# A two-lane decoder kernel: additions of inputs and biases on GpSimd, softplus order, first scaled state, lane table

**Profiler page.** How to read it: one execution, slowest core, us unless ns; L and a number is a source line. 1 busy time by engine, 2 the same in 40 slices (tenths; PEclk the granted TensorE clock), 3 DMA queues, 4 the chain that set the end, 5 groups by cost and what they waited for, 6 DMA issues and landing times.

```text
span 1086.6 us, 13799 instructions
## 1 busy us (share of the span) xinstructions
PE 816.7 (75%) x4536; PEld 591.9 (54%) x4536; DVE 768.4 (71%) x1635; ACT 697.3 (64%) x2068; POOL 298.3 (27%) x175
## 2 busy tenths in 40 slices
PE   1769485677898788988786775766688889988882
PEld 1547244566565546566555454455556664565562
DVE  1167845777755558899989677657865556999994
ACT  1423559997667665896754357678665777796660
POOL 3021102776455401000011213437554541000000
PEclk9888696988989888999999786789988999989997
DMA  8200001221100000000100001122210000000000
GB/s 239 60 1 2 0 25 49 78 78 59 49 1 1 1 0 1 18 1 1 27 1 10 1 22 30 40 60 76 71 39 1 0 1 1 1 1 1 1 1 21
DMA packets 27250, 29.06 MB, mean 27 GB/s; under 512 B 7220, under 2 KB 17194, under 8 KB 27178
## 3 DMA queue, kind: packets, MB, share of 16 engines
q1 hardware_dynamic: 25208, 26.20, 8.3%
q10 hardware_dynamic: 1970, 1.97, 0.6%
HBM read 26.33 MB, written 1.84 MB: 26 GB/s over the span
## 4 chain that ended last, share of the span: by engine, by line
DVE 35%; PE 30%; ACT 17%; issue 6%; POOL 6%; DMA 1%; POOLq 0%; DVEq 0%; ACTq 0%
DVE mem L1786 10%; ACT mem L1310 7%; POOL mem L1846 5%; DVE mem L1610 5%; DVE mem L1769 5%; ACT mem L1354 4%; PE ps L879 2%; PE ps L984 2%; PE ps L932 2%; PE ps L1105 2%; PE ps L1058 2%; DVE x L1414 2%; PE ps L846 2%; PE ps L888 1%; PE ps L1007 1%
## 5 line engine op out<-in xcount | busy, mean ns | idle before, releaser
L1826 POOL TENSOR_TENSOR rs<-ve,minus_half 128x4 f32<-128x4 f32 (+1 forms) x56 | 88.5, 1580 | 536.0 <-DVE ve L1407 422.2
L1610 DVE TENSOR_TENSOR_SCAN mem<-mem,ps 128x1024 f32<-128x1024 f32 x64 | 145.2, 2281 | 65.1 <-PE ps L879 64.8
L1846 POOL TENSOR_TENSOR mem<-mem 128x1024 f32<-128x1024 f32 x64 | 151.7, 2379 | 141.8 <-DVE mem L1610 129.0
L1105 PE MATMUL ps<-ident,mem 128*128 128x128 f32 x1024 | 140.6, 288 | 42.3 <-DVE mem L1786 37.8
L1786 DVE SCALAR_TENSOR_TENSOR mem<-mem 128x1024 f32<-128x1024 f32 x128 | 161.0, 1281 | 14.3 <-ACT mem L1354 11.8
L1354 ACT ACTIVATE mem<-mem 128x32 f32<-128x32 f32 x768 | 167.0, 314 | 3.7 <-PE ps L1105 3.7
L1105 PEld LDWEIGHTS ps<-ident,mem 128*128 128x128 f32 x1024 | 119.1, 148 | 82.5 <-DVE mem L1786 65.1
L1136 ACT ACTIVATE mem<-ps 128x1024 f32<-128x1024 f32 (+6 forms) x128 | 94.1, 748 | 108.2 <-PE ps L1058 52.5
L1310 ACT ACTIVATE mem<-ps,mem,rs 128x77 f32<-128x77 f32 x256 | 102.3, 437 | 45.3 <-DVE mem L1663 45.3
L1240 ACT ACTIVATE mem<-mem,m_A 128x511 f32<-128x511 f32 x128 | 84.1, 711 | 48.6 <-DVE mem L1610 46.6
L879 PE MATMUL ps<-ident,mem 128*128 128x128 f32 x512 | 79.3, 307 | 42.8 <-DVE mem L1610 26.4
(11 more groups left out here) (237 smaller groups left out, 1331.1 us busy)
## 6 DMA issues: line engine op xcount, KB each, us to landing
mem<-bc_rows SPq DMA_DIRECT2D x64, 256.0 KB, 3.3
mem<-in_x_dram SPq DMA_DIRECT2D x4, 256.0 KB, 3.0
mem<-key_rows SPq DMA_DIRECT2D x2, 512.0 KB
out_dram<-x SPq DMA_DIRECT2D x4, 256.0 KB, 2.3
mem<-in_mask_BxSxS_ik_dram SPq DMA_DIRECT2D x4, 154.0 KB, 3.1
mem<-n_L_ffn_expert_down_dram SPq DMA_DIRECT2D x1, 512.0 KB
mem<-in_L_xattn_Wo_dram SPq DMA_DIRECT2D x1, 512.0 KB
mem<-in_L_xattn_Wv_dram ACTq DMA_DIRECT2D x1, 512.0 KB
```

What stands on the lines that cost most here:

```text
L1105: mm = pe.matmul(ps[:, e // 4, (e % 4) * P:(e % 4 + 1) * P], WH[s][:, (k * PH + h) % WB, e * P:(e + 1) * P], ident[:], start=(h == 0 and e ...
L1610: nc.vector.tensor_tensor_scan((HS, TU)[n % 2][s][:].rearrange(flat), dA[s][:, n % 2].rearrange(flat), dbu.rearrange(flat), 0.0, ALU.mult, ...
L1846: nc.gpsimd.tensor_tensor(HC[s][:, n % 2], (HS, TU)[n % 2][s][:], spread(CQ[s][:, n % 2, :], 1, DJ), ALU.mult)\
```

**Old kernel.**

- time, median of 3 runs: 1079.09 us (1075.49 to 1084.47)
- profiled execution: its own time, span: 1088.42 us, 1086.6 us
- granted TensorE clock, mean: 0.884
- busy PE / DVE / ACT / POOL: 816.7 / 768.4 / 697.3 / 298.3 us
- chain that ended last, by engine: DVE 35%, PE 30%, ACT 17%, issue 6%, POOL 6%

**Reference program.**

```python
x = layernorm(x + hyena(x))          # ends in  (v * streams[0]) @ w_out + b_out
x = layernorm(x + cross0(x, ctx))    # attention, then xhat * gamma + beta
x = layernorm(x + bitffn(x))         # ends in  xq @ wq + b2
x = layernorm(x + scan(x))
x = layernorm(x + cross1(x, ctx))    # ends in  einsum('bqhe,hed->bqd', o, Wo) + bo
x = layernorm(x + experts(x))

# scan
u     = silu(x @ W_in[:, :256]);  res = x @ W_in[:, 256:]
delta = softplus(u @ W_delta + b_delta)
Bm, Cm = u @ W_B, u @ W_C            # 16 states
for t in range(512):
    h = exp(delta[t] * A) * h + delta[t] * Bm[t] * u[t]
    y[t] = einsum('dn,n->d', h, Cm[t])
y = (y + u * D_param) * silu(res);  return y @ W_out
```

**Modification.** GpSimd computes X + bias into R (`biased`) for the four sublayers, with a semaphore `xb_ready`. TensorE adds R with one identity matmul in hyena and cross1; in cross0 and bitffn VectorE reads R, and neither TensorE nor ScalarE's copy into R2 takes part. In the scan, Exp and Ln of softplus are put ahead of the copies of B and C; the transposed delta*u goes to banks 0 and 1, the first DZ is scaled from there, and the copy into DUT comes after it. The table of lane runs is made anew for every engine (its strings are cut below).

```diff
--- before.py
+++ after.py
@@ -293,12 +293,12 @@
 
         TURNS = dict(
             x_loaded=16, ctx_loaded=16, mask_loaded=16, stored=16, x_ready=6, turned=14, xT_ready=9,
-            u_ready=6, conv0=2, v1_ready=1, y_ready=1, v3_ready=1, o_ready=5, var_ready=14, rstd_ready=14,
+            u_ready=6, conv0=2, v1_ready=1, y_ready=1, v3_ready=1, o_ready=4, var_ready=14, rstd_ready=14, xb_ready=4,
             s_ready=9, l_ready=9, p_ready=9, pT_ready=1, q_ready=5, qT_ready=5, h_ready=4, hpre_ready=4,
             g_ready=8, silu_u=2, silu_r=2, d_ready=2, bc_ready=2, delta_ready=2, bc_sb=2,
             bc_out=16, C_even=128, C_odd=128, dA_ready=16, dz_ready=16, dbu_done=16, scan_done=16,
-            hc_done=16, y_acc=17, yg_ready=1, k_ready=5, ksq_ready=2, kn_ready=1, kT_ready=1, v_ready=4,
-            v_sb=4, qsq_ready=4, xr_ready=1, sim_ready=4, sim_sb=4, wh_ready=32, wh_used=32, z_ready=8,
+            hc_done=16, y_acc=17, yg_ready=1, k_ready=5, ksq_ready=2, kn_ready=1, kT_ready=1, v_ready=3,
+            v_sb=3, qsq_ready=4, xr_ready=1, sim_ready=4, sim_sb=4, wh_ready=32, wh_used=32, z_ready=8,
             g_sb=8, hw_ready=4, pair_full=18, pair_free=18, aq_ready=4, own_done=26, pn_ready=8, wT_ready=12,
             asum_ready=6, softplus_step=4, kvar_ready=1, krstd_ready=1, m_sb=2, ssq_done=4,
             rd_ready=8, wT_turned=12, at_used=12)
@@ -575,31 +575,33 @@
         MEM = dict(k=14.5, kT=32.0, v=(36.5, 38.5, 42.5), stage=4.5)
 
         LANE_RUNS = dict(
-            sync=("1 1 4 4 5 1 1 1 2 1 3 1 1 1 2 7 ...
+            sync=("1 1 5 2 1 2 2 2 2 1 2 2 2 2 1 2 ...
...
 
         def in_turn(program, lane_runs):
 
@@ -720,12 +722,11 @@
                         mm = pe.transpose(PS[s][:, bank, k * P:(k + 1) * P], of[:, k, :], ident[:])
                     mm.then_inc(G("turned", s), 1)
 
-                def added(to, of, bias):
-
-                    pe.matmul(to, ident[:], of[:].rearrange("p k d -> p (k d)"), start=True, stop=False,
+                def added(s, to, turn_of):
+
+                    w.reach(G("xb_ready", s), turn_of)
+                    pe.matmul(to, ident[:], R[s][:].rearrange("p k d -> p (k d)"), start=True, stop=False,
                               skip_group_check=True)
-                    return pe.matmul(to, ident[:], spread(bias[:], 1, NB), start=False, stop=False,
-                                     skip_group_check=True)
 
                 def hyena(s, b):
                     ps = PS[s]
@@ -757,7 +758,7 @@
                     yield 3.2
                     w.reach(G("conv0", s), 2)
                     pe.wait_ge(p_late, ALL_LATE)
-                    added(ps[:, 1, :], XI[s], b_out)
+                    added(s, ps[:, 1, :], 1)
                     yield 4
                     w.next(G("v3_ready", s))
                     for k in range(NB):
@@ -788,8 +789,6 @@
                         mm = pe.matmul(ps[:, 3, k * P:(k + 1) * P], PT[s][:, k * P:(k + 1) * P], CT[s][:],
                                        start=True, stop=True)
                     mm.then_inc(G("o_ready", s), 1)
-                    yield 3.1
-                    added(ps[:, 2, :], X[s], beta).then_inc(G("o_ready", s), 1)
 
                 def bitffn(s, b):
                     ps = PS[s]
@@ -817,11 +816,8 @@
                             mm = pe.transpose(ps[:, k, :].bitcast(BF16)[:, j * P:(j + 1) * P],
                                               HQ[s][:, k, j * P:(j + 1) * P], ident_bf[:])
                         mm.then_inc(G("turned", s), 1)
-                    yield 4.5
-                    w.next(G("qT_ready", s), 2)
-                    added(ps[:, 1, :], X[s], b2).then_inc(G("v_ready", s), 1)
                     yield 5
-                    w.next(G("qT_ready", s), NB - 2)
+                    w.next(G("qT_ready", s), NB)
                     for k in range(NB):
                         for j in range(FK):
                             mm = pe.matmul(ps[:, 0, k * P:(k + 1) * P], HT[s][:, k, j, :], q2T[:, j, :],
@@ -860,19 +856,17 @@
                     mm.then_inc(G("bc_ready", s), 1)
                     yield 2.8
                     w.next(G("delta_ready", s), 2)
-                    w.next(G("bc_sb", s))
+                    w.next(G("bc_sb", s), 2)
                     for k in range(NB):
                         for j in range(DJ):
                             at = k % 2 * DI + j * P
-                            mm = pe.transpose(ps[:, 2 + k // 2, at:at + P], DU[s][:, j, k * P:(k + 1) * P], ident[:])
+                            mm = pe.transpose(ps[:, k // 2, at:at + P], DU[s][:, j, k * P:(k + 1) * P], ident[:])
                     mm.then_inc(G("turned", s), 1)
                     for n in range(NS + 1):
                         if n < NS:
                             yield (3.7, 4.0)[s] + n
                             w.next(G("dz_ready", s))
-                            if n == 0:
-                                w.next(G("xT_ready", s))
-                            else:
+                            if n >= 1:
                                 w.next(G("scan_done", s))
                             for j in range(DJ):
                                 for k in range(NB):
@@ -881,6 +875,8 @@
                             mm.then_inc(G("dbu_done", s), 1)
                         if n >= 1:
                             yield (4.2, 4.8)[s] + n
+                            if n == 1:
+                                w.next(G("xT_ready", s))
                             w.next(G("hc_done", s))
                             for k in range(NB):
                                 for j in range(DJ):
@@ -1013,7 +1009,7 @@
                     yield 10 + off
                     scores(0)
                     yield 10.5 + off
-                    added(ps[:, 3, :], X[s], a_bo)
+                    added(s, ps[:, 3, :], 4)
                     due = None
                     for u in range(2 * NB):
                         if u + 1 < 2 * NB:
@@ -1192,9 +1188,6 @@
                             yield 4
                         turned(s, HT[s][:, k].rearrange("p a b -> p (a b)"),
                                ps[:, k, :].bitcast(BF16)[:, 0:F], "qT_ready")
-                    yield 4.6
-                    w.reach(G("v_ready", s), len(GROUPS) + 1)
-                    copy(R2[s][:].rearrange("p k d -> p (k d)"), ps[:, 1, :], G("v_sb", s))
 
                 def scan(s, b):
                     ps = PS[s]
@@ -1218,17 +1211,17 @@
                                                    bias=m_bdelta[:, j:j + 1])
                         ins.then_inc(G("softplus_step", s), 1)
                     yield 2
+                    w.next(G("softplus_step", s), DJ)
+                    nc.scalar.activation(SPE[s][:], SPA[s][:], ACT.Exp, scale=-1.0).then_inc(G("softplus_step", s), 1)
+                    yield 2.2
+                    w.next(G("softplus_step", s))
+                    nc.scalar.activation(SPA[s][:], SPE[s][:], ACT.Ln, bias=1.0).then_inc(G("softplus_step", s), 1)
+                    yield 2.6
                     w.next(G("bc_ready", s))
                     copy(BCR[s][:], ps[0:2 * NS, 3, :], G("bc_sb", s))
-                    yield 2
+                    yield 2.7
                     w.next(G("bc_ready", s))
                     copy(BT[s][:].rearrange("p k n -> p (k n)"), ps[:, 0, 0:NB * NS], G("bc_sb", s))
-                    yield 2.2
-                    w.next(G("softplus_step", s), DJ)
-                    nc.scalar.activation(SPE[s][:], SPA[s][:], ACT.Exp, scale=-1.0).then_inc(G("softplus_step", s), 1)
-                    yield 2.4
-                    w.next(G("softplus_step", s))
-                    nc.scalar.activation(SPA[s][:], SPE[s][:], ACT.Ln, bias=1.0).then_inc(G("softplus_step", s), 1)
                     for n in range(NS):
                         yield 3 + n
                         if n == 0:
@@ -1242,9 +1235,16 @@
                         ins.then_inc(G("dA_ready", s), 1)
                         if n == 0:
                             yield 3.4
-                            turned(s, DUT[s][:].rearrange("p (a b) c -> p a (b c)", a=2), ps[:, 2:4, :], "xT_ready")
+                            w.next(G("turned", s))
+                            w.next(G("bc_sb", s), 2)
+                            for k in range(NB):
+                                ins = nc.scalar.activation(DZ[s][:, 0, k, :], ps[:, k // 2, k % 2 * DI:(k % 2 + 1) * DI],
+                                                           ACT.Identity, scale=BT[s][:, k, 0:1])
+                            ins.then_inc(G("dz_ready", s), 1)
+                            yield 3.5
+                            copy(DUT[s][:].rearrange("p (a b) c -> p a (b c)", a=2), ps[:, 0:2, :], G("xT_ready", s))
                             w.reach(G("xT_ready", s), XT_TURNS)
-                            w.next(G("bc_sb", s), 2)
+                            continue
                         yield 3.5 + n
```

(53 more changed lines are left out.)

**Predicted.** It took the front half of each pass as bound by lane chains across engines and the scan by GpSimd. Savings of 8 us a pass, 16 for two, plus 1 gave 1079.1 - 17 = 1062 us, 8 times in 10 between 1045 and 1079.

**Outcome.** The kernel now needs 3.2% less time.

| | before | after |
|---|---|---|
| time, median | 1081.78 us (4 runs) | 1047.24 us (1040.47 to 1050.58, 4 runs) |
| profiled execution: its own time, span | 1088.42, 1086.6 us | 1050.58, 1048.7 us |
| granted TensorE clock, mean | 0.884 | 0.885 |
| busy PE / DVE / ACT / POOL, us | 816.7 / 768.4 / 697.3 / 298.3 | 791.5 / 766.1 / 688.7 / 317.8 |

The ratio is 0.9681, 95% interval 0.9611 to 0.975: 34.5 us less. TensorE lost 25 us of work and ScalarE 9, GpSimd gained 20, VectorE is as before, and the mean clock is the same.

A forecast was written before the change was run, and what follows sets the result against it.

The forecast's parts named there:

- The scan is held by GpSimd and doesn't shorten: Scan: GpSimd's 64 products of 2.38 us set its length, so an earlier start moves all that follows; 3 of 4 us counted.
- the other side: Remade table: GpSimd's 16 additions each delay a root by 1.2 us, scan and experts lose as much; near 1092 us; slower 0.10.
- Additions, 5 us a pass and 1 us later: Front half of each pass: some 11 of 13.4 us leave the first chain, 5 us a pass counted; 1 us for later TensorE work.
- An addition on GpSimd costs 1.2 us and can be done long before it is read: Moved additions: 1.2 us estimated for 512 columns on a nearly idle GpSimd, done long before they are read.
- Softplus ahead of the copies, 3 us a pass: Scan start on ScalarE: Exp no longer waits for the B and C matmuls, about 3 us.
- First state from PSUM, 1 us a pass: Scan start: first scaled state taken from PSUM without the 1.01 us copy before it, 1 us more.

**Why the prediction was right in direction, and half the size.**

The main cause of the 34.5 us (1081.8 to 1047.2, ratio 0.9681) is the remade table of lane runs together with the start of the scan sublayer that it was made with. With all new operations in the old order the kernel took 1087.2 us beside 1084.2 for before, so the operations alone give nothing. With the new order and the old operations it took 1076.1, 8 us less. With the new order and the new start of the scan, and only the additions left on TensorE, it took 1051.0, 33 us less. The prediction had 17 us, from the operations alone. That 1047.2 still fell between its 1045 and 1079 was luck in part: the range was wide, and most of the gain came by a way that the prediction had ruled out.

- *The scan is held by GpSimd and doesn't shorten.* This is the step that failed. Its 64 products of 2.38 us are 76 us for each of the two passes, but the scans took 114 and 150 us, and GpSimd had 141.8 us of idle time ahead of them, most of it behind VectorE's scan. Under the new order the scans took 97 and 118 us. In pass 1 lane 1 had left the scan sublayer 34 us behind lane 0 and now leaves it 7 us behind. In pass 2 it follows lane 0 into the scan by 30 us instead of 70 (starts of L1601, the product delta*u: 631.6 and 661.5 us, before 648.5 and 718.8). The eight kernels profiled agree: with the old order the lag was 65 and 70 us and the scans of pass 2 took 149 and 150 us; with the new order it was 30 to 35 us and they took 115 to 124. Shorter scans are not enough: the old operations in the new order had them, 98 and 120 us, and the kernel gained 8 us.
- *The remade table was counted as a risk only*, with 1092 us as the other side. It was the part without which the operations gained nothing. (The 1092 also doesn't follow from its terms: 16 additions of 1.2 us are 19 us, and as much again on top of 1062 is 1100.)
- *Additions, 5 us a pass and 1 us later.* With the additions put back on TensorE in the new order the kernel took 1051.0 us, 3.8 more in all, which can't be told from nothing. Their time in the chain of waits (5.6% of 60 to 300 us) was not their price: in the new order lane 0's product with w_out is no longer queued behind lane 1's additions. Lane 0's first x came at 66.7 us instead of 73.1, and with the additions back it came at 65.3, in an execution whose inputs had landed 2.4 us sooner.
- *An addition on GpSimd costs 1.2 us and can be done long before it is read.* The size was right: 16 of 1.26 to 1.28 us. But three of them stand in the chain that ended last (at 68.16, 529.89 and 553.95 us), the last of them right ahead of a reciprocal root on GpSimd, as the prediction's other side had feared. Three others each held up a VectorE operation beside them by about 1 us, a cost that the prediction had at nothing (the last section has the rows).
- *Softplus ahead of the copies, 3 us a pass.* The mechanism was right, the start of the first scan comes 5 us sooner; but with it undone the kernel took 1048.4 us, 1.1 more, which can't be told from nothing. The sublayer behind takes the 5 us up.
- *First state from PSUM, 1 us a pass.* Undone alone it cost 11.7 us (1058.9). In that kernel TensorE's clock was at 0.53 for a product of lane 1 in pass 2, which nearly doubled it (6.55 against 3.70 us for 8 records), and the scans of pass 2 were 5 us longer. With softplus undone too it was 17.6 us (1064.8). Why it is worth so much more than its copies is open beyond these 5 us.

Where the time goes is seen from when lane 1 wrote its new x, in us from the start of one profiled execution of each kernel:

| kernel | bitffn, pass 1 | scan | experts | bitffn, pass 2 | scan | experts |
|---|---|---|---|---|---|---|
| before | 140.9 | 307.6 | 592.1 | 679.8 | 831.3 | 1072.2 |
| new order, old operations | 141.2 | 284.0 | 546.9 | 651.7 | 795.8 | 1054.2 |
| new order, old start of the scan | 136.5 | 280.0 | 542.4 | 640.4 | 787.0 | 1047.9 |
| new order, additions on TensorE | 137.2 | 275.2 | 536.4 | 636.6 | 777.6 | 1036.2 |
| after | 136.4 | 273.5 | 538.4 | 632.8 | 773.2 | 1034.1 |

With the new order alone, lane 1 ends pass 1 45 us sooner than before, and 18 are left at the end. Against after it loses 20 us: 5 ahead of the first scan sublayer and 6 in it, 10 from the end of pass 1 to the end of bitffn in pass 2, and 4 in the second scan sublayer, less what the other stages give back. Additions on TensorE go with 6 to 7 us of this in the front of pass 2, with either start of the scan (105 against 98 us, 100 against 94). That is the prediction's 5 us a pass as a stage, though less of it shows in the median. These are single executions, and stages with the same operations differ between them by up to 10 us (the experts of pass 1 took 175 us after the change, and 185 with either half of the scan's start undone), so a difference of a few microseconds in one row is no proof.

The terms don't add up, and they can't: what an edit gives depends on the order that it stands in. The operations together cost 3 us in the old order and gain 29 in the new one (1076.1 to 1047.2). Put in one after another under the new order (old operations 1076.1, additions 1064.8, first state 1048.4, softplus 1047.2) the additions seem to be worth 11 us; taken out of the whole change they are worth 4. The intervals of these two sizes overlap, so they may be the same.

On TensorE's clock: after the change it was at 0.50, which is 1.2 of 2.4 GHz, from 630 to 636 us, where TensorE waited for delta*u and was busy for 2.82 of 6 us. It was at 1.00 from 642 us, after a stretch of 5.48 us busy of 6. The Trainium skill ("TensorE: Matmul & The Clock Gate", section "What's actually happening") says that half the clock is the state at rest and that activity lifts it. The trace agrees in this.

**What to carry to other kernels.**

In a kernel of two interleaved lanes, look first at when each lane ends each stage. One lane alone in a stage that is a chain over all engines cost nearly double for each step here (6.1 against 3.3 us), part of it behind the other lane's work in the same queues. A stage is held by an engine only if that engine is busy nearly all of its window: GpSimd, busy for 76 of 114 us, did not hold it. Time an edit to in-order queues together with the order made for it, since each half alone can show next to nothing (+0.5% and -0.7%, together -3.2%).

**What the runs showed of the hardware.**

A VectorE operation can be stretched by GpSimd. L1601, the product of delta and u in SBUF, takes 1.23 us by itself (631.62 us) and took 3.12 us where it began during a GpSimd product. The timeline of after:

```profile
660.34 3.24 POOL L1867 TENSOR_TENSOR mem<-mem 128x1024 f32<-128x1024 f32 x1 [7.04 <-DVE mem L1610]
...
661.55 3.12 DVE L1601 TENSOR_TENSOR mem<-mem 128x1024 f32<-128x1024 f32 x1
```

L1598, a VectorE addition with two inputs in SBUF as well, took 2.08 us where it began during the product of 165.48 us, and 1.20 to 1.23 us otherwise. Both it and the slow L1601 ended 1.1 us after the GpSimd product did, as if they had stood until it was done. It goes the other way too: at 660.18 us L1598 began first and kept its 1.20 us, and the product beside it took 3.24 instead of 2.37 us. The Trainium skill ("GPSIMD Engine Reference", Specifications) states that GpSimd's SBUF interfaces are shared with VectorE and that instructions with two SBUF inputs contend. The trace agrees for L1601 and L1598, which have two. It shows the same for one that reads a single tensor from SBUF: L1583, a TENSOR_SCALAR of 128x512, took 2.11 us (646.56 us) during a product instead of 0.43. The scan L1610, with one input in PSUM, kept its 2.26 to 2.29 us.

So an addition moved to GpSimd isn't free where VectorE works from SBUF beside it. Three of the 16 additions had such an operation beside them, each time one that stands in the chain that ended last:

```profile
103.81 1.26 POOL L1832 TENSOR_TENSOR r<-x,b 128x512 f32<-128x512 f32 x1
103.94 1.15 DVE L1515 TENSOR_TENSOR st<-st,rs 128x4 f32<-128x4 f32 x1 [0.60 <-POOL rs L1826]
...
539.55 1.86 DVE L1439 SCALAR_TENSOR_TENSOR mem<-mem,conv_w 128x511 f32<-128x511 f32 x1
539.59 1.26 POOL L1832 TENSOR_TENSOR r<-mem,b_out 128x512 f32<-128x512 f32 x1 [1.23 <-DVE x L1414]
...
589.31 1.26 POOL L1832 TENSOR_TENSOR r<-x,b 128x512 f32<-128x512 f32 x1
589.55 1.05 DVE L1515 TENSOR_TENSOR st<-st,rs 128x4 f32<-128x4 f32 x1
```

L1515, an operation on 4 columns, took 0.15 to 0.16 us all eight times of before, and here it ended within 0.03 us of the addition. L1439 took 0.74 to 0.75 us its other seven times, and all eight times of before. By the profile it began 0.04 us ahead of its addition and was 1.1 us longer all the same. The three are 3 us together, which the kernel's time can't show apart from the rest: with the additions back on TensorE it was not clearly different (1051.0 against 1047.2 us).
